# Two-layer graph network, first convolution: a table of scaled LayerNorm rows, projected behind the aggregation, with degrees from a two-digit histogram

**Trace summary.** How to read it: one execution, slowest core, us unless ns; L and a number is a source line. 1 busy time by engine, 2 the same in 40 slices (tenths; PEclk the granted TensorE clock), 3 DMA queues, 4 the chain that set the end, 5 groups by cost and what they waited for, 6 DMA issues and landing times.

```text
span 4631.0 us, 34712 instructions
## 1 busy us (share of the span) xinstructions
PE 2830.9 (61%) x10533; PEld 2186.9 (47%) x10533; DVE 1519.3 (33%) x3670; ACT 438.1 (9%) x1165; POOL 3090.4 (67%) x3237
## 2 busy tenths in 40 slices
PE   6987556555555555555565656566565656566565
PEld 4755444444444444444444544444444544445443
DVE  6555222222222222222222333333333333333357
ACT  0036100000000000000000000000000000000022
POOL 1000677777777777777776777777777777777755
PEclk7578787878888878788887888887887778888865
DMA  1013344444444444444433454555455455554456
GB/s 47 0 65 126 115 119 119 118 117 119 119 119 117 118 119 118 119 116 119 119 112 110 130 131 132 133 132 130 132 133 133 130 131 132 133 132 132 127 140 180
DMA packets 318141, 552.51 MB, mean 119 GB/s; under 512 B 79671, under 2 KB 217961, under 8 KB 317993
## 3 DMA queue, kind: packets, MB, share of 16 engines
q0 software_dynamic: 153184, 410.14, 32.8%
q1 hardware_dynamic: 164810, 140.59, 10.1%
HBM read 485.84 MB, written 64.63 MB: 119 GB/s over the span
## 4 chain that ended last, share of the span: by engine, by line
PE 56%; issue 23%; DVE 18%; DMA 1%; ACT 1%; SPq 1%; POOL 0%; DVEq 0%; ACTq 0%; POOLq 0%
PE agg L861 27%; PE pD L861 14%; DVE sel L1082 8%; DVE acc L1250 5%; PE pA L759 5%; PE agg L805 5%; PE pT L753 2%; PE pX L759 2%; DVE stats L1040 1%; DVE sel L1219 0%; PE pA L887 0%; POOL G L529 0%; DMA out_dram<-xin 0%; ACT h L575 0%; DVE sel L1216 0%
## 5 line engine op out<-in xcount | busy, mean ns | idle before, releaser
L529 POOL DMA_INDIRECT G<-tab,idx x3126 | 2957.3, 946 | 1439.0 <-issue 1432.9
L861 PE MATMUL agg<-G,sel 128*128 128x256 f32 x4192 | 1382.0, 483 | 1079.1 <-issue 945.9
L861 PEld LDWEIGHTS agg<-G,sel 128*128 128x128 f32 x4192 | 992.0, 247 | 1344.3 <-issue 1046.2
L861 PE MATMUL pD<-G,sel 128*128 128x256 f32 x2080 | 683.9, 482 | 533.1 <-issue 469.3
L861 PEld LDWEIGHTS pD<-G,sel 128*128 128x128 f32 x2080 | 492.3, 247 | 664.5 <-issue 516.1
L1250 DVE SCALAR_TENSOR_TENSOR acc<-agg,here,acc 128x256 f32<-128x256 f32 x262 | 126.8, 484 | 1852.2 <-PE agg L861 1852.1
L1082 DVE TENSOR_TENSOR sel<-rel,pA 128x1024 f32<-128x1024 f32 x392 | 474.3, 1211 | 0.0
L1250 DVE SCALAR_TENSOR_TENSOR acc<-pD,here,acc 128x256 f32<-128x256 f32 x130 | 62.9, 484 | 909.2 <-PE pD L861 909.2
L805 PE MATMUL agg<-sel,ones_b 128*1 128x80 bf16 x1568 | 224.9, 322 | 6.0 <-DVE sel L1096 6.0
L805 PEld LDWEIGHTS agg<-sel,ones_b 128*1 128x1 bf16 x1568 | 162.0, 103 | 69.0 <-DVEq L1102 6.4
L529 POOL DMA_INDIRECT lg<-ltab,fst x98 | 118.9, 1213 | 76.3 <-DMA ltab<-xin 32.8
(11 more groups left out here) (153 smaller groups left out, 1856.9 us busy)
## 6 DMA issues: line engine op xcount, KB each, us to landing
G<-tab,idx POOLq DMA_INDIRECT x3126, 2.8
acc<-tab SPq DMA_DIRECT2D x196, 128.0 KB, 2.8
xtab<-xin SPq DMA_DIRECT2D x98, 130.0 KB, 2.3
tab<-G SPq DMA_DIRECT2D x14, 896.0 KB, 4.1
tab<-tsb SPq DMA_DIRECT2D x98, 128.0 KB, 2.6
xres<-acc SPq DMA_DIRECT2D x98, 128.0 KB
xin<-xres SPq DMA_DIRECT2D x14, 896.0 KB, 5.6
xin<-in_x_dram SPq DMA_DIRECT2D x97, 128.0 KB, 2.9
```

The lines of the kernel that those rows point to most:

```text
L529: return pool.indirect_dma_start(out=to, out_offset=None, in_=table, in_offset=bass.IndirectOffsetOnAxis(ap=index, axis=0))
L861: ins = pe.matmul(sums[H % SUMS], sel[:, H % RING * CPH + j, :], G[:, H % PORTIONS * CPG + j, :], start=(j == 0), stop=(j == CPH - 1))
```

**Starting point.**

| what | value |
|---|---|
| time, median of 3 runs | 4633.52 us (4631.58 to 4635.6) |
| the profiled execution: its time / span | 4632.85 us / 4631.0 us |
| busy over the span: PE, VectorE, ScalarE, GpSimd | 2830.9, 1519.3, 438.1, 3090.4 us |
| 620 to 1500 us (880 us of the first convolution): PE, VectorE, GpSimd busy | 507.85, 193.47, 665.55 us |
| the same stretch: DMA share of 16 engines, rate | 0.41, 118 GB/s |
| 2490 to 4250 us (1760 us of the second convolution): PE, VectorE, GpSimd busy | 1071.46, 606.80, 1331.63 us |

**Task.**

```python
def gcn(x, W, b, src, dst, n):          # src, dst with one self loop per node added
    h = x @ W
    deg = segment_sum(ones, dst, n)
    dinv = where(deg > 0, rsqrt(deg), 0)
    out = segment_sum(h[src] * (dinv[src] * dinv[dst])[:, None], dst, n)
    return out + b

h = maximum(layernorm(x), 0)
h = h @ W_pre + b_pre
h = relu(gcn(h, W1, b1, ...))
h = relu(gcn(h, W2, b2, ...))
x = x + h @ W_post + b_post
h = maximum(layernorm(x), 0)
x = x + gat(h, src, dst, weight, attn_l, attn_r)   # needs two gathered rows per node
```

**Modification.**

- The degrees are counted in 7 groups of 14 tiles. Each destination is split into a low digit (32 values) and a high digit (8 values, relative to the tile). VectorE makes one-hot values of both in bf16; one matmul takes the low one-hots of 4 chunks as weights (128 columns) and their high one-hots (32 columns), so a half of 8 chunks takes 2 matmuls instead of 8. The blocks that belong together are masked out, summed, and placed by 8 small matmuls per group.
- The LayerNorm of a group (moments, variance) stands between the units of the count in one instruction stream; the count's result gives `dinv` per group, without a trip through device memory.
- `tab1` holds `dinv[n] * relu(LN(x[n]))` (256 values), `dinv[n]` itself and three zeros: 260 floats per row instead of 256. ScalarE makes it in place with the scale and bias of one ReLU. No transposes and no projection stand in the prologue; x is loaded through 7 batch buffers.
- In the first convolution a gather brings 260 floats, the sums have 257 columns, and when a tile is complete it is turned, then multiplied by `W_pre W1` (4 matmuls of 128 columns) with `b_pre W1` times the summed `dinv` as a third term (2 matmuls), then bias, ReLU and the projection by W2 as before.
- The branch for edge lists that don't fit the windows is rewritten as well; it isn't taken with these inputs.

```diff
-DWIN = 80
-DEG = 28
+LOW = 32
+QUART = 8
+UNITS = 7
+BR = 4
...
+    W = D + 4
+    GT = 2 * FB
+    NG = TILES // GT
+    XB = min(7, BATCHES - 1)
...
-    tab1 = nc.dram_tensor("tab1", (NP, D), F32).ap()
+    tab1 = nc.dram_tensor("tab1", (NP, W), F32).ap()
...
-        G = sb("G", [P, SLOTS, D])
+        G = sb("G", [P, SLOTS, W])
...
# sync: loads of x and stores of tab1
+            for n in range(BATCHES):
+                sp.wait_ge(p_h, FB * (n + 1))
+                sp.wait_ge(p_col, n // 2 + 1)
+                sp.dma_start(tab1[n * FB * P:(n + 1) * FB * P, :].rearrange("(t p) d -> p t d", p=P),
+                             xb[:, n % XB, :, :]).then_inc(p_w[n % XB], 16)
+                if n >= 1 and n - 1 + XB < BATCHES:
+                    sp.wait_ge(p_w[(n - 1) % XB], 16)
+                    load_batch(n - 1 + XB)
...
# gpsimd: gathers of a convolution
-                            gather(G[:, s * CPG + j, :], table, idx[:, n * CPG + j:n * CPG + j + 1]).then_inc(g_in[s], 16)
+                            gather(G[:, s * CPG + j, 0:width(c)], table, idx[:, n * CPG + j:n * CPG + j + 1]).then_inc(g_in[s], 16)
...
# scalar: prologue
+            for g in range(NG):
+                act.wait_ge(p_v, g + 1)
+                act.activation(roots[:, g % 2, 1, :], roots[:, g % 2, 0, :], ACT.Sqrt).then_inc(p_sd, 1)
+                act.wait_ge(p_ln, g + 1)
+                for m in range(GT):
+                    rows_m = xb[:, (2 * g + m // FB) % XB, m % FB, 0:D]
+                    act.activation(rows_m, rows_m, ACT.Relu, bias=norms[:, g % 2, 1, m:m + 1],
+                                   scale=norms[:, g % 2, 0, m:m + 1]).then_inc(p_h, 1)
...
# scalar: a tile of the first convolution
-            def relu_rows(c, t):
-
-                T = t + c * TILES
-                act.wait_ge(c_T, T + 3)
-                act.wait_ge(c_a, T + 1)
+            def lift(t):
+
+                act.wait_ge(c_T, t + 3)
+                act.copy(zc[:, :, :].rearrange("p k n -> p (k n)"), pT[0][:, 0:D])
+                act.copy(sd_row, pT[0][0:1, D:D + P]).then_inc(c_l, 1)
+
+            def relu_mixed(t):
+
+                act.wait_ge(c_m, t + 1)
+                act.wait_ge(c_a, t + 1)
+                for m in range(KH):
+                    ins = act.activation(z[:, m, :], pX[:, m * P:(m + 1) * P], ACT.Relu, bias=b1_c[:, m:m + 1])
+                ins.then_inc(c_z, 1)
...
# tensor: the count
+            def degrees(g):
+
+                pe.wait_ge(d_sum, g + 1)
+                at = pX[:, g * GT:(g + 1) * GT]
+                for a in range(4):
+                    pe.matmul(at, place[:, a, :], counts[:, g * GT + 1:(g + 1) * GT + 1, a], start=(a == 0), stop=False)
+                    ins = pe.matmul(at, place[:, a, :], counts[:, g * GT:(g + 1) * GT, 4 + a], start=False, stop=(a == 3))
+                ins.then_inc(d_deg, 1)
+
+            for g in range(NG):
+                first = group_halves(g)[0]
+                for u, hs in enumerate(units(g)):
+                    unit = g * UNITS + u
+                    pe.wait_ge(d_sel, unit + 1)
...
+                        for q in range(2):
+                            lo, hi = (n - hs[0]) * (CPH // 4) + q, (n - first) * CPH + 4 * q
+                            ins = pe.matmul(census[g % 2][:, t * CW:(t + 1) * CW], ones_low[unit % BR][:, lo, :, :].rearrange("p v j -> p (v j)"),
+                                            ones_high[g % 2][:, :, hi:hi + 4],
...
-            with pe.If(bad == 0):
-
-                with pe.Fori(0, HALVES // DEG) as u:
-                    for n in range(DEG):
-                        q = n % RING
-                        pe.wait_ge(d_sel[q], u * (DEG // RING) + (n // RING + 1))
-                        pe.wait_ge(d_add, u * DEG + (n + 1))
-                        for j in range(CPH):
-                            ins = pe.matmul(agg[q % 2][0:1, 0:DWIN], ones_b[:, 0:1], selb[:, q, :, j],
-                                            start=(j == 0), stop=(j == CPH - 1))
-                        ins.then_inc(d_agg, 1)
-            pe.wait_ge(s_din, 16)
-            pe.transpose(pX[:, 0:TILES], degr, ident[0:TILES, 0:TILES]).then_inc(s_degT, 1)
-
-
-            def sequence(i):
-                done = i * (2 * FB)
-                for m in range(2 * FB + 1):
-                    if m < 2 * FB:
-                        pe.wait_ge(p_h, done + m + 1)
-                        transposes(pT[m % 2], lambda k: h[:, m % 2, k * P:(k + 1) * P], p_hT)
-                    if 1 <= m <= 2 * FB:
-                        q = (m - 1) % 2
-                        pe.wait_ge(p_hTc, done + m)
-                        dense(pA[q], lambda k: hT[:, q, k, :], Wc[:, :, :], p_a)
...
# tensor: a tile of the first convolution
+            def mix(t):
+
+                pe.wait_ge(c_l, t + 1)
+                pe.wait_ge(c_z, t + 1)
+                for m in range(KH):
+                    to = pX[:, m * P:(m + 1) * P]
+                    for k in range(KH):
+                        pe.matmul(to, Wc[:, k, m * P:(m + 1) * P], zc[:, k, :], start=(k == 0), stop=False)
+                    ins = pe.matmul(to, bc_row[0:1, m * P:(m + 1) * P], sd_row, start=False, stop=True)
+                ins.then_inc(c_m, 1)
...
-                ins = pe.matmul(sums[H % SUMS], sel[:, H % RING * CPH + j, :], G[:, H % PORTIONS * CPG + j, :],
+                n_c = D if c else D + 1
+                ins = pe.matmul(sums[H % SUMS][:, 0:n_c], sel[:, H % RING * CPH + j, :], G[:, H % PORTIONS * CPG + j, 0:n_c],
                                 start=(j == 0), stop=(j == CPH - 1))
...
# vector: the count and the LayerNorm, one stream
+            def low_ones(g, u, hs):
+
+                unit = g * UNITS + u
+                at, n = (hs[0] - group_halves(g)[0]) * CPH, len(hs) * CPH
+                if unit >= BR:
+                    dve.wait_ge(d_cnt, unit - BR + 1)
+                dve.tensor_tensor(ones_low[unit % BR][:, 0:n // 4, :, :],
+                                  low_b[:, at:at + n].rearrange("p (q j) -> p q j", j=4).unsqueeze(2)
+                                  .to_broadcast([P, n // 4, LOW, 4]),
+                                  iota_low[:, 0:n // 4, :, :], ALU.is_equal).then_inc(d_sel, 1)
...
+            def tally(g):
+
+                nt = min(GT, TILES - 1 - g * GT)
+                dve.wait_ge(d_cnt, UNITS * (g + 1))
+                dve.tensor_tensor(picked_n[:, g % 2, 0:nt, :], census[g % 2][:, 0:nt * CW].rearrange("p (t w) -> p t w", w=CW),
+                                  same.unsqueeze(1).to_broadcast([P, nt, CW]), ALU.mult).then_inc(d_evac, 1)
...
+            for g in range(NG):
+                digits(g)
+                for u, hs in enumerate(units(g)):
+                    low_ones(g, u, hs)
+                    if g >= 1:
+                        if u == 0:
+                            tally(g - 1)
+                        if u == 1:
+                            tally_sum(g - 1)
+                        if u == 3:
+                            with_loop(g - 1)
+                        if u == 4:
+                            rooted(g - 1)
+                        if u == 5:
+                            scales(g - 1)
+                    for m in (2 * u, 2 * u + 1):
+                        ins = moments(g, m)
...
+                variances(g)
+            tally(NG - 1)
+            tally_sum(NG - 1)
+            with_loop(NG - 1)
+            rooted(NG - 1)
+            scales(NG - 1)
...
```

More of the change, by code:

```diff
@@ new lines, in build_gnn @@
+        prod = part(A4 + 3 * KH * D + 2 * D, KH * 2 * D).rearrange("p (k a d) -> p k a d", k=KH, a=2)
+        bpre_c = part(A4 + 5 * KH * D + 2 * D, KH)
+        assert A4 + 5 * KH * D + 2 * D + KH <= SLOTS * W
+        xinF = xin[:, :, :, :].rearrange("p b t d -> p (b t d)")
+        BW = LOW * 5 * CPH // 2
+        ones_low = [xinF[:, s * BW:(s + 1) * BW].bitcast(BF16).rearrange("p (q v j) -> p q v j", v=LOW, j=4) for s in range(BR)]
+        iota_low = xinF[:, BR * BW:(BR + 1) * BW].bitcast(BF16).rearrange("p (q v j) -> p q v j", v=LOW, j=4)
@@ new lines, in build_gnn @@
+        assert (BR + 1) * BW <= 2 * FB * D
+        AW = QUART * GC // 2
+        ones_high = [selF[:, s * AW:(s + 1) * AW].bitcast(BF16).rearrange("p (v c) -> p v c", v=QUART) for s in range(2)]
+        iota_high = selF[:, 2 * AW:3 * AW].bitcast(BF16).rearrange("p (v c) -> p v c", v=QUART)
+        low_b = selF[:, 3 * AW:3 * AW + GC // 2].bitcast(BF16)
+        high_b = selF[:, 3 * AW + GC // 2:3 * AW + GC].bitcast(BF16)
+        S1 = 3 * AW + GC
+        tstart, hstart, first_h, over = [selF[:, S1 + k * HALVES:S1 + (k + 1) * HALVES] for k in range(4)]
@@ new lines, in build_gnn @@
+        S2 = S1 + 4 * HALVES
+        moms = selF[:, S2:S2 + 6 * GT].rearrange("p (t v) -> p t v", v=6)
+        msum, mdif, vsum, msq = [selF[:, S2 + (6 + k) * GT:S2 + (7 + k) * GT] for k in range(4)]
+        S3 = S2 + 10 * GT
+        fsum = selF[:, S3:S3 + 5]
+        pidx = selF[:, S3 + 5:S3 + 6]
```

(153 more changed lines are left out.)

775 lines of the change are left out of this document (381 added, 394 removed).

**Predicted.** VectorE was to bound the prologue and GpSimd's gathers to keep their pace after it. From 4633.5 us, 283 us came off for the earlier first gather and 5 us were added between convolutions: 4355 us, range 4332 to 4395.

**Outcome.** Faster: a run takes 6.5% less time than it did.

| | before | after |
|---|---|---|
| median | 4631.9 us (4628.11 to 4635.6, 8 runs) | 4330.3 us (4329.43 to 4331.24, 8 runs) |
| span of the profiled execution | 4631.0 us | 4328.8 us |

The ratio after to before is 0.9349, 95% interval 0.9339 to 0.9359: 302 us less.

The account below looks back on a forecast made before the run.

Parts of the forecast that it names:

- the extra PE work per tile: First convolution: roughly 2 to 3 us more PE work per tile of 20 us fits into idle time; 1.25 us cadence stays.
- The rival: Gathers: 1,040 bytes cost more than 1,024, 0.2 us more on each of 1,563, about 4668 us; slower given 0.04.
- VectorE bounds the prologue: Prologue after the change: VectorE should set its time, with 150 us of work before the last group's tail.
- the last group's tail: End of the prologue: degrees, root, 14 ReLUs of 588 ns and a store of 4 us add 18 us.
- VectorE's work: Prologue: one-hots, moments, small operations, window checks, selection offsets and attention weights on VectorE total 150 us.
- Low one-hots: Count on VectorE: 196 x 256 low-digit values at the old one-hot's rate, about 38 us.
- moments: LayerNorm on VectorE: 98 moments of 256 values, about 42 us.
- the rest: VectorE in the prologue: digit splitting, masks, sums, small operations 40 us; window checks, selection offsets, attention weights 20 us.
- The start: Start of the prologue: loading and turning destinations takes about 22 us ahead of VectorE's work.
- waits: Prologue: waits between the engines add perhaps 10 us.
- the gap between the convolutions: Between the two convolutions: the longer tile chain delays the second's start by some 5 us.
- running both halves together: Prologue: count and LayerNorm run together, listed among the changes that bring the first gather near 200 us, 283 us earlier.

**Why the prediction was right in its direction and too high in its time.**

**The main cause of the 302 us.** The first gather starts 316.0 us earlier, at 167.0 instead of 483.0 us, and every gather behind it keeps its pace; 14 us are given back between the two convolutions. Some two thirds of the 316.0 us come from the count, which held the chain for 224.92 us in the kernel before, and one third from a shorter LayerNorm part. A kernel in which only the order differs (the whole count first, LayerNorm behind it) serves as a bridge. In the kernel before, LayerNorm's work takes the chain at 290.5 us:

```profile
290.46 1.18 PE pT L753 x4
```

In the bridge that is at 85.9 us, and its first gather starts at 160.8 us. So the 316.0 us divide:

| part of the prologue | before | bridge | change |
|---|---|---|---|
| up to where LayerNorm takes the chain | to 290.5 us | to 85.9 us | -204.6 us |
| LayerNorm, to the first gather | 192.5 us | 74.9 us | -117.6 us |
| both in one stream instead | | 160.8 to 167.0 us | +6.2 us |

The first line is the count: with it left out of the kernel before, the first gather came 225.2 us earlier (257.8 us); the bridge keeps 204.6 us of that, as its two-digit count takes time of VectorE's. In the second line the projection alone was worth 27.9 us (first gather at 455.1 us with only that taken out of the kernel before), since the loads of x then held the stage with waits of 35.4 us. What the rest needs is the seven buffers, which in the bridge are loaded while the degrees are counted: with three of them the bridge's LayerNorm part took 156.3 us instead of 74.9, and VectorE waited 87.1 us for x. How much of the remaining difference (192.5 to 156.3 us) the single pass of ScalarE brings, without a bias add and a second scaling, was not tried by itself. Nor was the kernel after, with its one stream, tried with fewer buffers: that they matter as much there is argued from the bridge, not shown. What its trace does show is that with seven VectorE waits for no load of x between 15 and 167 us. The prediction's sum has no term for these loads, and doesn't name the buffers that this rests on.

**Right: the convolution keeps its pace.** The prediction said that the extra PE work per tile fits into idle time and that gathers stay 1.25 us apart. In the first convolution PE's busy time rose from 1120.08 to 1370.33 us of 1953, and the stage took 1953 us in both. The rival, a gather of 1,040 bytes that costs more than one of 1,024, did not happen: 946 ns in both.

**Right: VectorE bounds the prologue after the change, up to the last group's tail.** With the low one-hots (0/1 rows of the destinations' low digit) built twice VectorE's busy time grew by 33.7 us and the first gather came 31.2 us later.

**Wrong in size: VectorE's work, 150 us forecast and 114.89 us measured.** This is the step that failed and that put the time outside the range: the prediction added up VectorE's work between the start and the last group's tail. Low one-hots were put at 38 us and took 33.3, high ones 10 and 7.6, moments 42 and 36.5; the rest (digit splitting, masks, small operations, window checks, weights) was put at 60 us and took 37 in this stretch, with another 8.88 us of VectorE's work in the tail. The rest was the least supported term and missed by most. The other terms of the way to the first gather missed by less. The start was put at 22 us and took 15: the chain now holds one turning of 3.0 us, that of the destinations, where before it held two, one behind the other. The other way, waits were put at 10 us and the stream held 17.1 (132 less 114.89), 13.8 of them for the matmuls that place the degrees, and the tail took 20 us instead of 18. Together: first gather at 167 instead of 200 us, -7 - 35 + 7 + 2. That start and waits cancel is luck.

**Wrong in size: the gap between the convolutions, 5 us more forecast and 14.1 more measured.** The product by `W_pre W1`, with its copies and its ReLU, stands once in the chain between the last gather and the last sum (3.4 us) and three times, one after the other, in that of the last tiles. With that product left out the gap was 19.7 us, against 34.3 with it and 20.2 before the change. Inside the convolution the same work cost nothing.

The two misses partly cancel, which is luck as well: 4355 - 33 + 9 is 4331 us.

**Wrong in the picture: that running both halves together matters.** The prediction counted it among the things that shorten the prologue. With the count first and the LayerNorm behind it the first gather started at 160.8 us, 6.2 us earlier than in one stream, and the kernel took 4326.0 us against 4330.3. Both halves use VectorE, and its work from 15 us to the first gather is the same in either order, 123.8 us in one stream and 124.0 us one behind the other. The one stream waits 17.5 us for the matmuls that place the degrees, which the serial order doesn't; that one waits 6.1 us for roots and 2.6 us for x instead. All this was measured with seven buffers of x. This did not move the forecast time, as the sum was taken over VectorE's work in either case.

**What to carry to other kernels.**

Where the next stage needs a whole table, whatever holds the chain ahead of its first gather is worth nearly its full time, until something else holds it (225.2 us for the count, only 27.9 for the projection): look there first, and move work into the stage of the gathers, where they hide it, but count its latency for the tail that drains before the next stage. When two stages use the same engine, interleaving them saves no work on it; the gain comes from the work taken off the chain and from buffers that let loads run ahead during the stage before. In a sum of many small terms the one without a row behind it is the one to widen the range for.

**What the runs showed of the hardware.**

A matmul that contracts one row cost about as much as one that contracts 128. In the first convolution after the change the bias term (L939, one row of weights) and the product (L938, 128 rows), both of 128 columns, stand so (mean ns behind the comma):

```profile
L938 PE MATMUL pX<-xin,Wc 128*128 128x128 f32 x752 | 200.8, 418 | 0.0
L938 PEld LDWEIGHTS pX<-xin,Wc 128*128 128x128 f32 x752 | 178.2, 308 | 35.0 <-issue 16.6
L939 PE MATMUL pX<-xin,bc_row 1*128 1x128 f32 x376 | 136.5, 460 | 0.0
...
L939 PEld LDWEIGHTS pX<-xin,bc_row 1*128 1x128 f32 x376 | 85.9, 283 | 39.4 <-issue 36.2
```

For the weight load the Trainium skill says as much ("TensorE: Matmul & The Clock Gate", section "LDWEIGHTS (loading the stationary operand)"): its time goes by the columns, not by the contracted rows. The trace agrees, with 283 ns for one row beside 308 ns for 128.

Small VectorE operations that depend on nothing started before the one in front had ended. Three independent ones, and two that each wait for the one before, from VectorE's timeline of the kernel after:

```profile
129.17 0.18 DVE L1140 TENSOR_TENSOR sel<-sel 128x14 f32<-128x14 f32 x1
129.26 0.18 DVE L1141 TENSOR_TENSOR sel<-sel 128x14 f32<-128x14 f32 x1
129.36 0.18 DVE L1142 TENSOR_TENSOR sel<-sel 128x14 f32<-128x14 f32 x1
129.57 0.17 DVE L1143 SCALAR_TENSOR_TENSOR sel<-sel 128x14 f32<-128x14 f32 x1
129.78 0.17 DVE L1144 SCALAR_TENSOR_TENSOR sel<-sel 128x14 f32<-128x14 f32 x1
```

0.09 to 0.10 us from start to start without a wait, 0.21 us with one, at 0.17 to 0.18 us each.

TensorE's granted clock was 0.50, its lower level of 1.2 GHz, through the whole count of the kernel before, while its records fill 224.90 of 225.50 us there. In the profiled executions of four of the experiments (both reordered kernels, the doubled one-hots and the one without the new product) a gather took 949 ns instead of 946, which over 3,126 gathers is 9 us. In the three of these kernels that ran four times, the other three times are 8 to 11 us shorter (4361.71 to 4362.26 us beside 4371.29 with the doubled one-hots), so their medians hardly hold it; the single time of 4416.15 us with three buffers does, so its first gather is what is compared. What sets the longer time stays open.
